# A transformer tower on eight cores: a quadrant-wise inverse, experts paired over 64-feature pieces, and a new order of small steps

## The diff under test

- The inverse keeps one 38 x 38 matrix per head. Six pairs of heads are stacked in the partitions 0 and 64, and each head's product runs in one quadrant of the array. An iteration is factored: `W = X X / ALPHA + X`, `V = -X X / BETA + (X + SHIFT I)`, and `X` becomes `STEP * (V W)`.
- The features are cut as 96 + 96, and for the experts as three pieces of 64, duplicated in both partition halves. Two units are computed as a pair: up products by row halves, down products by column halves.
- The value products of the second attention of both groups stand behind the scores of the second group. The value bias goes through the projection and is added to its bias.
- One of the normalizations is taken from the first one's variance. The steps of both groups alternate behind the inverse, with fewer idle matmuls; a Gelu on one element stands before the last steps.
- The first transfers come in three pieces, with the constants and most of the positions later. The first expert block has eight units, the others six. The outputs are issued by two queues.

```diff
+NP = H // 2
+HP = 128
+ALPHA = float(min(np.roots([1.0, 7.0, 15.0, 13.0]).real))
+BETA = 7.0 + ALPHA
+SHIFT = 13.0 / ALPHA / BETA
+STEP = 0.25 * ALPHA * BETA
-LEAD = 8
-H_BANKS = 4
+H_BANKS = 6
+FIRST_BLOCK = 8
+BLOCKS = [range(0, FIRST_BLOCK)] + [range(j, min(j + H_BANKS, EU)) for j in range(FIRST_BLOCK, EU, H_BANKS)]
-FILL = {(0, 6): 8, (1, 3): 6, (0, 9): 6, (0, 10): 4, (1, 6): 9, (1, 8): 5, (1, 9): 9, (1, 10): 4, (1, 11): 8}
+FILL = {(0, 3): 11, (0, 9): 8, (0, 11): 8}
...
-        LAG = 4
+        LAG = 1
...
+        for k in range(2 * ITERS + LAG):
+            SEQUENCE += [("I", t, k - t * LAG) for t in range(OT) if 0 <= k - t * LAG < 2 * ITERS]
+        for k in range(11):
+            SEQUENCE += [("C", 0, k), ("C", 1, k)]
+        SEQUENCE += [("C", 0, 11)]
...
+            for piece in range(PIECES):
+                ks = slice(piece * PC // PIECES, (piece + 1) * PC // PIECES)
+                sp.dma_start(wtok[:, ks, :], w_tok[:, ks, :]).then_inc(tok_in[piece], 16)
+                sp.dma_start(pt_own[:, 0, ks, :], pat_own[:, 0, ks, :]).then_inc(tok_in[piece], 16)
...
-            def half_step(t, k, q):
+            def half_step(s, k):
...
-                for i in range(GU):
-                    last = mm(inv_bank[t][q][0:R, i * R:(i + 1) * R], left[:, i, :], right[:, i, :], start=True, stop=True)
-                last.then_inc(half_ps[t][q], 1)
+                for h in range(H):
+                    p, half, rows = h // 2, HALF_ROWS[h % 2], slice(h % 2 * 64, h % 2 * 64 + S)
+                    last = mm(inv_bank[s][rows, p * S:(p + 1) * S], left[half, p, :], right[half, p, :], start=True, stop=True)
+                last.then_inc(half_ps[s], 1)
...
-                    values2(t, 1)
+                    if t == OT - 1:
+                        for i in range(OT * PER):
+                            values2(i // PER, i % PER)
...
-                dst = h_bank[j % H_BANKS][:, 0:OWN_COLS]
-                mm(dst, w1t[0][:, e, w], xm[0][:, :], start=True, stop=False)
-                mm(dst, w1t[1][half, e // 2, w], xm[1][half, :], start=False, stop=True).then_inc(h_ps, 1)
...
+                    for c in range(KC):
+                        for i, rows in enumerate(HALF_ROWS):
+                            last = mm(h_bank[hidden_bank(j + i)][:, 0:OWN_COLS], w1t[rows, e, f // 2, c, :], xm[rows, c, :],
+                                      start=(c == 0), stop=(c == KC - 1))
...
-                for k, m in enumerate((128, KB)):
-                    c = f * D + k * 128
-                    last = mm(y_bank[k][0:m, 0:OWN_COLS], w2t[:, e, c:c + m], ht[:, j % RING, :], start=(j == 0), stop=False)
...
+                    for c in range(KC):
+                        for i, rows in enumerate(HALF_ROWS):
+                            e, f = (j + i) // FC, (j + i) % FC
+                            last = mm(y_bank[rows, c * OWN_COLS:(c + 1) * OWN_COLS], w2t[:, e, f * D + c * 64:f * D + (c + 1) * 64],
+                                      ht[:, (j + i) % RING, :], start=(j == 0 and i == 1 and c == 0), stop=(j + 2 == EU and c == KC - 1))
...
-                        V.scalar_tensor_tensor(W[t][q][:, :, :], X[t][q][:, :, :], -W_OF_X, P[t][q][:, :, :], ALU.mult, ALU.add)\
-                            .then_inc(w_done[t][q], 1)
...
+                        VE.scalar_tensor_tensor(W[s][0:HP, :, :], pairs(inv_bank[s]), 1.0 / ALPHA, X[s][0:HP, :, :],
+                                                ALU.mult, ALU.add).then_inc(vw_done[s], 1)
...
+                        VE.scalar_tensor_tensor(V[s][0:HP, :, :], pairs(inv_bank[s]), -1.0 / BETA, V[s][0:HP, :, :],
+                                                ALU.mult, ALU.add).then_inc(vw_done[s], 1)
```

More of the change, by code:

```diff
@@ L37 @@
 PC = PD // 128
-KB = D - 128
+PIECES = 3
+KB = D // 2
 OT = 2
@@ L156, in build @@
         embedding.close()
[L157 to L160, removed]
+        X = [sb(f"x_{s}", [128, NP, S]) for s in range(OWN)]
+        V = [sb(f"v_{s}", [128, NP, S]) for s in range(OWN)]
+        W = [sb(f"w_{s}", [128, NP, S]) for s in range(OWN)]
+        gall = [sb(f"gall_{s}", [128, NP, S]) for s in range(OWN)]
+        at = sb("at", [S, OWN, H, S])
         ht = sb("ht", [128, RING, OWN_COLS])
         cb = sb("cb", [128, E, OWN_COLS])
-        assert nc.sbuf_base >= embedding_end
+        if nc.sbuf_base < embedding_end:
+            sb("embedding_rest", [128, (embedding_end - nc.sbuf_base) // 4])
         qm = sb("qm", [128, NG, IMAGES, HU, S], scoring)
         kt = sb("kt", [128, NG, KEY_IMAGES, HALVES, S], scoring)
-        xta = sb("xta", [128, COLS], scoring)
-        xtb = sb("xtb", [128, COLS], scoring)
+        xt = sb("xt", [KB, 2, COLS], scoring)
         ex = sb("ex", [R, UNITS, S], scoring)
@@ L219, in build @@
         minus_half = cst[:, C_HALF:C_HALF + 1]
[L220 to L224, removed]
+        stack = cst[:, C_STACK:C_STACK + 64]
+        ones = cst[:, C_ONE:C_ONE + 128]
+        w1t = sb("w1t", [128, E, FC // 2, KC, 128])
+        cmbt = sb("cmbt", [128, OWN_COLS])
+        wqk = [[sb(f"wqk{l}{k}", [KB, 2 * NG, 128]) for k in range(2)] for l in range(2)]
+        wv = [[sb(f"wv{l}{k}", [KB, (D, NU * UW)[l]]) for k in range(2)] for l in range(2)]
+        wproj = [sb(f"wproj{l}", [(KB, 128)[l], NG, D]) for l in range(2)]
         bproj = [sb(f"bproj{l}", [OR, D]) for l in range(2)]
@@ L227, in build @@
         bk = sb("bk", [128, NG])
-        bv = sb("bv", [S, NU * UW])
-        aff = sb("aff", [128, 8])
-        wr = [sb(f"wr{k}", [(128, KB)[k], E]) for k in range(2)]
+        bv = sb("bv", [128, NG, OR])
+        aff = sb("aff", [KB, 4])
+        aff2 = sb("aff2", [128, 2 * KC])
+        wr = sb("wr", [64, KC, E])
         br = sb("br", [OR, E])
         b1t = sb("b1t", [128, E, FC])
-        b2t = sb("b2t", [E, D])
-        pickt = sb("pickt", [E, E, 128])
+        b2t = sb("b2t", [128, D])
+        pickt = sb("pickt", [128, E, 128])
         hown = sb("hown", [OR, OT, D])
@@ L334, in wide, with pairs, images_of @@
             return ap.unsqueeze(2).to_broadcast([ap.shape[0], ap.shape[1], n])
-        def gall_group(t, q):
-            return gall[:, t * PER + q // 2, q % 2 * GU:(q % 2 + 1) * GU, :]
+        def pairs(b):
+            return b[0:HP, 0:NP * S].rearrange("p (a n) -> p a n", n=S)
+        def images_of(t):
+            return range(t * PER, (t + 1) * PER)
         def unit_view(b, n, w=S):
@@ L352, in build @@
                      "A2 A3 V0 X16 X17 V1").split()
[L354 to L357 removed]
+        POOL_ORDER = "R2 R3 R4 C0 N0 N1 R5 N2 N3 R6 N4 N5 R7 N6 N7 R8 N8 N9 R9 N10 N11 N12 N13 N14 N15 N16 N17".split()
+        LAG = 1
         SEQUENCE = []
[L359 to L366, removed]
+        for k in range(2 * ITERS + LAG):
[3 more added lines that the diff above has]
+        SEQUENCE += [("C", 0, 11)]
         def spread_copy(copy, i):
@@ L372, in spread_copy, with run_sequence @@
                         spread_bank[i][:, 0:n * OWN_COLS].rearrange("p (e n) -> p e n", e=n))
-        def run_sequence(inverse, chain):
-            for kind, t, k in SEQUENCE:
+        def run_sequence(inverse, chain, last=len(SEQUENCE)):
+            for kind, t, k in SEQUENCE[0:last]:
                 if kind == "I":
@@ L379, in run_sequence, with run_experts @@
                     chain(t, k)
[L381 to L390, removed]
+        def run_experts(units, down, chain):
+            for n, block_units in enumerate(BLOCKS):
+                units(block_units)
+                if n == 0:
+                    chain(1, 11)
+                    chain(1, 12)
+                elif down:
+                    down(BLOCKS[n - 1])
+            if down:
+                down(BLOCKS[-1])
         def run(order, steps):
@@ L397, in _ @@
         def _(sp):
[L399 to L402, removed]
+            for piece in range(PIECES):
+                ks = slice(piece * PC // PIECES, (piece + 1) * PC // PIECES)
+                sp.dma_start(wtok[:, ks, :], w_tok[:, ks, :]).then_inc(tok_in[piece], 16)
+                sp.dma_start(pt_own[:, 0, ks, :], pat_own[:, 0, ks, :]).then_inc(tok_in[piece], 16)
             sp.dma_start(pt_own[:, 1, :, :], pat_own[:, 1, :, :]).then_inc(patches_in[1], 16)
-            sp.dma_start(posb[:, :, :], pos).then_inc(pos_in, 16)
-            sp.dma_start(btok[:, :, :], b_tok).then_inc(pos_in, 16)
-            sp.dma_start(cst[:, :], consts).then_inc(consts_in, 16)
+            sp.dma_start(posb[:, 0, :], pos[:, 0, :]).then_inc(pos_in[0], 16)
+            sp.dma_start(btok[:, 0, :], b_tok[:, 0, :]).then_inc(pos_in[0], 16)
             for t in range(XT):
@@ L425, in _ @@
             for e in range(E):
-                half = e % 2 * KB
-                sp.dma_start(w1t[0][:, e, :], w1[e, 0:128, :]).then_inc(w1_in, 16)
-                sp.dma_start(w1t[1][half:half + KB, e // 2, :], w1[e, 128:D, :]).then_inc(w1_in, 16)
+                sp.dma_start(w1t[:, e, :, :, :], w1[e]).then_inc(w1_in, 16)
```

(154 more changed lines are left out.)

449 lines of the change are left out of this document (231 added, 218 removed).

## The computation

```python
h = patches @ W + b; h = concat([0, h]) + pos            # 32 images, 37 tokens, D = 192
# landmark attention on x = layernorm(h): 12 heads of 16, padded to 64 tokens, 64 landmarks
attn2 = softmax(q_landmarks @ k_landmarks^T)
z = attn2^T / (max(col_sums) * max(row_sums))            # the maxima run over all images and heads
for _ in range(6):
    xz = attn2 @ z
    z = 0.25 * z @ (13 I - xz @ (15 I - xz @ (7 I - xz)))
h = h + (attn1 @ (z @ (attn3 @ v))) @ w_proj^T + b_proj
u = layernorm(h)
x = u + mha(layernorm(u)*g1 + b1)                        # 12 heads, softmax
xm = layernorm(x)*g2 + b2
for e in range(8):                                        # all experts, dense, top-2 weights
    y += combine[:, e] * (gelu(xm @ w1[e] + b1[e]) @ w2[e] + b2[e])   # 192 -> 768 -> 192
out = h + x + y
```

## Where the time went without the edit

| what | value |
|---|---|
| time, median of 3 (lowest to highest) | 369.5 us (366.42 to 369.97) |
| span of the profiled execution (its slowest core) | 378.8 us by the page, 379.3 us by the answers; cores from 353.3 |
| TensorE busy | 358.3 us, 95% |
| VectorE, ScalarE, GpSimd busy | 138.8, 85.8, 70.4 us |
| granted clock, mean of core 7 | 0.671 |
| start of the inverse, of the first up product, end of the last down product | 108.4, 220.8, about 369 us |

### Profiler output for the unedited kernel

One profiled execution on the slowest core, in us unless ns is written; L12 is line 12 of the kernel. 1 busy time (PEld: TensorE's weight loads), 2 busy tenths in 40 slices (PEclk: granted clock), 3 DMA queues, 4 the chain that ended last, 5 costly groups with the idle time before them and its releaser, 6 DMA issues.

```text
span 378.8 us, 4190 instructions; the slowest of 8 cores (353.3 to 379.3 us)
## 1 busy us (share of the span) xinstructions
PE 358.3 (95%) x1584; PEld 252.4 (67%) x1584; DVE 138.8 (37%) x403; ACT 85.8 (23%) x234; POOL 70.4 (19%) x116
## 2 busy tenths in 40 slices
PE   7799999999999999859999999999999999999992
PEld 6676757745699999757677776555555555555550
DVE  0324728364644999993442523111111111111000
ACT  1045242445141344112031142111111111111000
POOL 3403313121233677570011000000000000000000
PEclk9978888888855888775585997555555555555555
DMA  7979910000195000000000000000000000000000
GB/s 189 313 217 237 235 35 0 0 2 0 25 311 165 2 2 0 3 0 0 2 1 0 2 0 3 0 0 0 2 0 0 0 0 2 0 0 0 0 0 12
DMA packets 7715, 16.64 MB, mean 44 GB/s; under 512 B 1710, under 2 KB 3080, under 8 KB 7696
## 3 DMA queue, kind: packets, MB, share of 16 engines
q1 hardware_dynamic: 7696, 16.39, 15.6%
HBM read 16.27 MB, written 0.11 MB: 43 GB/s over the span
## 4 chain that ended last, share of the span: by engine, by line
PE 82%; DVE 8%; issue 3%; DMA 3%; SPq 1%; ACT 1%; POOLq 0%; DVEq 0%; POOL 0%; ACTq 0%
PE ps L723 19%; PE ps L714 9%; PE ps L713 9%; PE ps L597 6%; PE ps L468 5%; DVE w_sb L986 5%; PE ps L516 4%; PE ps L498 4%; PE ps L497 4%; PE ps L451 3%; PE ps L524 3%; DMA pt_oth_sb<-pat_oth 3%; PE ps L447 2%; DVE x_sb L991 2%; PE ps L570 2%
## 5 line engine op out<-in xcount | busy, mean ns | idle before, releaser
L723 PE MATMUL ps<-ht_sb,w2t_sb 128*128 128x152 f32 x192 | 74.9, 514 | 0.0
L723 PEld LDWEIGHTS ps<-ht_sb,w2t_sb 128*128 128x128 f32 x192 | 37.8, 258 | 29.8 <-issue 29.8
L1119 DVE TENSOR_TENSOR ht_sb<-ht_sb,cb_sb 128x152 f32<-128x152 f32 x48 | 14.7, 316 | 110.7 <-ACT ht_sb L868 110.4
L868 ACT ACTIVATE ht_sb<-ps,b1t_sb 128x152 f32<-128x152 f32 x48 | 18.3, 387 | 109.5 <-PE ps L714 109.5
L1175 POOL TENSOR_TENSOR t_sb<-x_sb,p_sb 114x228 f32<-114x228 f32 x48 | 37.1, 804 | 29.1 <-ACT p_sb L752 29.1
L713 PE MATMUL ps<-xma_sb,w1a_sb 128*128 128x152 f32 x96 | 39.2, 508 | 0.0
L714 PE MATMUL ps<-xmb_sb,w1b_sb 64*128 64x152 f32 x96 | 39.1, 505 | 0.0
L986 DVE SCALAR_TENSOR_TENSOR w_sb<-x_sb,p_sb 114x228 f32<-114x228 f32 x48 | 33.3, 741 | 8.7 <-ACT p_sb L752 8.4
L713 PEld LDWEIGHTS ps<-xma_sb,w1a_sb 128*128 128x128 f32 x96 | 22.5, 292 | 17.3 <-issue 17.2
L714 PEld LDWEIGHTS ps<-xmb_sb,w1b_sb 64*128 64x128 f32 x96 | 22.4, 289 | 13.4 <-issue 13.4
L597 PE MATMUL ps<-w_sb,p_sb 114*114 114x114 f32 x192 | 29.4, 323 | 0.1
(11 more groups left out here) (158 smaller groups left out, 349.0 us busy)
## 6 DMA issues: line engine op xcount, KB each, us to landing
w2t_sb<-w SPq DMA_DIRECT2D x8, 576.0 KB, 9.1
w1a_sb<-w SPq DMA_DIRECT2D x8, 384.0 KB, 8.7
pt_oth_sb<-pat_oth SPq DMA_DIRECT2D x8, 378.0 KB, 10.8
w1b_sb<-w SPq DMA_DIRECT2D x8, 192.0 KB, 9.3
wtok_sb<-w_tok SPq DMA_DIRECT2D x2, 288.0 KB, 4.7
wqk_sb<-wqk SPq DMA_DIRECT2D x2, 256.0 KB, 7.5
wproj_sb<-wproj SPq DMA_DIRECT2D x2, 192.0 KB
posb_sb<-pos SPq DMA_DIRECT2D x1, 288.0 KB, 5.7
```

The lines of the kernel that those rows point to most:

```text
L723: last = mm(y_bank[k][0:m, 0:OWN_COLS], w2t[:, e, c:c + m], ht[:, j % RING, :], start=(j == 0), stop=False)
L868: nc.scalar.activation(ht[:, j % RING, :], h_bank[j % H_BANKS][:, 0:OWN_COLS], ACT.Gelu, bias=b1t[:, e, f:f + 1])\
```

## On the chip

New time over old: 0.571, so faster.

| | before | after |
|---|---|---|
| median of 4 runs | 369.74 us (366.42 to 373.04) | 210.36 us (209.49 to 212.26) |
| ratio | | 0.571, 95% interval 0.565 to 0.578 |
| mean granted clock, by core | 0.671 to 0.760 | 0.944 to 0.977 |

In some executions the cores of one die run behind at a lower clock; ratios are of executions without this, and where a gain is given as a span, its lower end is the ratio's share of 369.7 us and its upper end the difference of the medians. To compare like with like, the stages are read on core 0 in both profiles. The slowest core of the profile before (core 7) was granted 0.81 in the front stages where core 0 was granted 1.00.

The account below looks back on a forecast made before the run. The prediction took TensorE at clock 0.50 to bound the experts, and VectorE and TensorE the inverse. From 369.5 us it took 41 (experts), 30 (inverse, chain, Gram) and 3 (first transfers, tail): 295.5, said as 295 us, range 275 to 318.

Parts of the forecast that it names:

- the experts stay at a granted clock of 0.50: Experts: TensorE busy all of 121 us at clock 0.50; new calls priced there, a unit from 3.1 to 2.25 us.
- The 0.80 us of a 128-wide call: Experts: time of one 128-wide call, used to price a unit at 1.60 + 1.50 = 3.1 us, 48 units 149 us.
- two halves overlap: Experts: paired units in two array halves take three calls' time instead of four; column halves had evidence, row halves were assumed.
- all 41 us of the experts: Experts: paired units at 2.25 us each, 108 us for the stage, 41 less than 149.
- The inverse, the chain of small steps and the Gram products: Inverse, chain and Gram together: 30 us saved, with dropped normalization, fillers gone, gram and value products at about half their time.
- not 7: Inverse: 7 us expected per iteration against about 8.2, with no reductions behind it.
- the 26 to 35 ns that were forecast: Inverse: time per small instruction when paired, 52 ns unpaired; 48 of them make a half-step of some 1.5 us instead of 2.51.
- the sum bounded them by 741: Inverse: VectorE products of 741 ns, eight per iteration, at most 5.9 us.
- The idle calls were not gone: Inverse, chain and Gram: the forecast counted the filler matmuls as gone, within its 30 us saving.
- First transfers and tail: Start and end of the kernel: 3 us saved together.
- The strongest way to the other side: Experts and inverse: row halves and quadrants run one after the other, about 380 us; chance of slower 0.03.

## Review

### Why the prediction was wrong

**The direction was right, the size wrong by more than half: 75 us were forecast and 159 measured.** The main cause of the gain is that the kernel before changed the shape of its matmuls at every call of the experts (128 and 64 rows, then 128 and 64 columns). That cost some 0.2 us per call at the full clock, and it kept TensorE at half clock for nearly the whole stage. The kernel before with even pieces of 96 + 96, the same number of calls and nothing paired, took 271.8 us against 369.7, and its experts 56 us instead of 154 on core 0. That is 94 to 98 of the 159 us.

1. **That the experts stay at a granted clock of 0.50 was the step that failed first.** The prediction took the clock as a property of the stage and priced each new call at the half clock. 0.50 is the lower of the engine's two levels (1.2 and 2.4 GHz), and the changed kernel ran the same stage at 1.00. With 14 idle matmuls once, ahead of the part where up and down products alternate, and nothing else changed, the kernel before ran that part at 1.00, a unit fell from 3.1 to 1.76 us, and the kernel took 315.7 us. So 51 to 54 of the 159 us can be had by the clock alone. The signs stood in the old trace: on every core the first up products cost 0.455 us at 1.00, until the clock fell to 0.50 with TensorE at work all the time. What made it fall is not shown: the kernel with even pieces fell at the same place on six cores and was back within 4 us, while the changing shapes stayed at 0.50 for over 130 us. The Trainium skill, "TensorE: Matmul & The Clock Gate", Part 1, says that the default state is throttled and activity releases it. By that rule the push should raise the clock, and the run with 14 idle calls agrees on the four cores that had fallen to 0.50; but a TensorE shown busy all of 110 us at 0.50, and still at 0.50 with two more idle calls in every unit (396.7 us), doesn't follow from it. There the measurement decides: being shown as busy isn't enough.

2. **The 0.80 us of a 128-wide call was read as the price of the work.** At the full clock such a call cost 0.455 us, of which 0.26 us is the stream of 152 columns and the rest the change of shape: with all calls 96 deep or 96 wide the pieces cost 0.26 us each at 1.00 and 0.51 at 0.50. The same 0.20 us appear in the front, where keys and queries of 252 columns cost 0.62 us per call in pieces of 128 + 64 and 0.42 in pieces of 96 + 96, at the same clock on the same core. From the kernel that holds the clock (315.7 us) to even pieces (271.8 us) it is 42 to 44 us more. The Trainium skill, "TensorEngine Tiling (Array Packing)", Key Properties, states that changing the tiling mode, not just the tile, drains TensorE; the 0.20 us per call agree with it, and so do the paired calls, which alternate between two tiles of one mode at 70 ns per instruction without a loss.

3. **That two halves overlap, rows as well as columns, was right, and it is a smaller gain than said.** Put on one half of the array, the paired calls cost 133 ns per instruction instead of 70, in the up products (row halves) as in the down products (column halves), and the kernel took 245.2 us, 35 more. But what pairing saves against full calls is padding: three calls' time instead of four. The prediction gave it all 41 us of the experts. Against even full calls it comes to 0.20 us per unit, 10 us for 48 units, an estimate from the costs of a unit in two kernels.

4. **The inverse, the chain of small steps and the Gram products were forecast at 30 us and gave 47 on core 0** (119.3 to 72.2 us). The inverse itself went from 67.6 to 32.7 us, what lies between it and the experts from 43.5 to 32.1. An iteration takes (116.1 - 83.4) / 6 = 5.5 us, not 7. The small instructions run at 20 ns each (128 of them in 2.54 us), but between such runs TensorE stands for 0.9 to 1.5 us without a wait that the profile shows; with these stops it is 27 to 31 ns, within the 26 to 35 ns that were forecast. VectorE's products took 389 and 385 ns, where the sum bounded them by 741. Before, the inverse also began at half clock, 0.50 in the window from 94 to 104 us on core 0, and after it ran at 1.00. How much of the 47 is clock and how much is quadrants, no run here separates. The idle calls were not gone, as the prediction had it: 27 of 59 are still there.

5. **First transfers and tail were put at 3 us; the front gave 10.1 and the tail 1.4.** Of the front, 40 key and query calls (32 of 252 columns, 8 of 152) at 0.20 us each are 8 us, an estimate, the change of shape again. The rest is an earlier start and wasn't taken apart.

The strongest way to the other side, that row halves run one after the other at about 380 us, didn't come about: even with everything on one half the kernel took 245 us, since the clock and the shapes were the greater part.

### What to carry to other kernels

Keep neighbouring matmuls in one class of shape: a depth or width of 192 is better cut 96 + 96 than 128 + 64, with the same number of calls (94 to 98 us here). Read the granted clock beside every price taken from a trace, and look whether the same call has another price elsewhere in the stage; where a dense stage sits at 0.50 though TensorE is always busy, try one unbroken run of idle calls right ahead of it before anything is rebuilt (51 to 54 us here). Pairing halves pays for the padding that it saves, after that.

### What was not expected of the hardware

- A stream of changing shapes (128 and 64 rows, then 128 and 64 columns), with TensorE busy all the time, stayed at 0.50 for over 130 us in the kernel before; behind a push of 28 idle instructions the same calls held 1.00 to the end of the experts, over 70 us. The two ends of this are 51 to 54 us apart. It isn't enough to come in at 1.00: without the push all eight cores fell from 1.00 early in the stage, and why is open. A stream of one kind brought itself from 0.50 to 1.00 (calls of 0.51 us turn into calls of 0.26 us).
- A change of shape costs 0.20 us at the full clock (0.455 against 0.26) and 0.29 at the half clock (0.80 against 0.51).
- Three calls for one half and then three for the other ran at 80 ns per instruction, almost as good as strict alternation at 70, while one half alone took 133. The halves ran side by side although the calls weren't in turn.
